# Letting the third layer's first tile in before the attention has ended, and running the last heads and the last batch's norm among its steps

## The chip, the cores and the metric

The kernel runs on one core of one Trainium2 chip. Times are device microseconds (us) of one launch. The kernel before took 1101.1 us (median of three runs, 1098.54 to 1103.89). The engines are named as in the profile: PE is the TensorE matrix engine, PEld its weight loads, DVE the VectorE, ACT the ScalarE, POOL the GpSimd, SP the engine that only issues DMAs.

## The reference

Four batches of 512 tokens with 128 features pass through a macaron block: half a step of a two-layer transformer, a causal attention with 16 heads, and the second half step of the same transformer.

```python
y = norm(x); y = layers(y)          # two layers, windowed attention + gated MLP
x = x + 0.5 * y
x = x + attention(norm(x))          # 16 heads, causal, over the 512 tokens
y = norm(x); y = layers(y)          # the same two layers again
x = x + 0.5 * y
# a layer, for each batch of 4 tiles of 128 tokens:
q, k, v = split(shift(y) @ wqkv);  q, k = rotary(l2norm(q)), rotary(l2norm(k))
y = y + softmax(mask(q @ k.T)) @ v @ wo      # each 64 tokens see 128 keys
y = y + (a * gelu(g)) @ w2          # a, g from norm(shift(y)) @ w1
```

The text numbers the layers 0, 1 (before the attention) and 2, 3 (after it); "the third layer" is layer 2.

## The kernel before, in words

Each engine's program is written out by hand, in order, and semaphores tie the engines together. Nothing is scheduled by a tool: an instruction stands where the Python code issues it, and an engine takes its instructions strictly in that order.

*The layers.* A layer works on 16 tiles of 128 tokens (4 batches of 4). `step(L, b, j)` is one tile's turn on an engine, and a step works on up to five tiles at once, each a stage further: the products q, k, v of tile t0, the rotation and transposes of t1, the scores and softmax of t2, the transposed probabilities and their product with v of t3, the projection of t4. On DVE the chain through a step is `normalise` (line 1212, q and k scaled by their norms, read from PSUM), then `rotate` (1226, times the cosine, both operands in SBUF), while POOL multiplies by the sine (1567, two instructions, both operands in SBUF); the sums 1237 (DVE) and 1580 (POOL) free PE's transposes (598).

*The attention.* The 64 (batch, head) pairs are taken two at a time in 32 units of work, in 36 rounds. In a round PE makes the untransposed scores of unit r (line 800, DVE takes their row maxima), the transposed scores of unit r-4 (818), which ACT turns into exponentials (1126, 1129), POOL zeroes what lies above the diagonal (1654, 1657), and in three slots the odd jobs: the transposed maxima (765), the product with the values of two older units (`pv`, 775), their transposition into token order (`o`, 781), the heads of a batch put together (`y`, 786) and projected (`project`, 789). From round 32 on there are no untransposed scores left, and rounds 32 to 35 hold only the last four units' transposed scores and slots.

*Between the attention and the third layer* stands a tail, written out (922 to 931 on PE, 1175 to 1182 on ACT, 1535 to 1537 on DVE): the last `pv`, `o`, `y` and `project`, and around them the norm of the four batches. A batch's norm is a product that takes the mean off (864, `centre`), its square (1038), a product that averages it (868), a logarithm and an exponential that give one over the deviation (1025, 1029), and two multiplications on DVE into `yT` (1310, 1311, `block_norm`). The norms of batches 0 to 2 don't depend on the last heads; that of batch 3 does. In the tail SP also loads the q, k, v weights again and POOL makes their low parts again (1673); both copies are still in SBUF from the first half.

```python
            slot(*TAIL[0])
            for b in range(3):
                norm_centre(b, 9)
            slot(*TAIL[1])
```

Of the kernel before, what the change touches and what calls it, by code (L numbers as in the profile page):

```python
# [112 lines left out]
def macaron(nc, x, W_attn, b_attn, W_proj, b_proj, wqkv, q_scale, k_scale, wo, ln_g, ln_b,  # L113
# [6 lines left out]
    with ctx:  # L120
# [145 lines left out]
        w_again = sem("w_again")  # L266
# [43 lines left out]
        w2_done = sem("w2_done")  # L310
        y_ready = sem("y_ready")
# [53 lines left out]
        def stages(L, b, j, live):  # L365


            return [(L, b, j) if live else None] + [tile(L, b, j, k) if live or j < k else None
                                                   for k in range(1, 5)]

# [124 lines left out]
        def _(sp):  # L495
# [63 lines left out]
        def _(pe):  # L559
            mm, tr = nc.tensor.matmul, nc.tensor.transpose  # L560

            def q_product(t):
                (L, b, j), n = t, num(t)
                pe.wait_ge(h_ready, n + 1)
                if isinstance(b, int) and n in (0, 16, 32):
                    pe.wait_ge(w_split, n // 16 + 1)
                if isinstance(b, int) and n == 0:
                    pe.wait_ge(vecs_done, 1)
# [19 lines left out]
            def qk_transposes(t):  # L588
# [3 lines left out]
                if isinstance(b, int) and n in (0, 32):  # L592
                    pe.wait_ge(hn_done, L // 2 * SECOND_NORM + 4)
# [109 lines left out]

            def step(L, b, j, live=True):
# [12 lines left out]
                if t0 is not None:  # L717
                    kv_products(t0)
                if mlp_due:
                    mlp_variance(t4)  # L720
                if t1 is not None:
                    qk_transposes(t1)
                if mlp_due:
# [137 lines left out]

            def norm_centre(b, wait_x):
# [74 lines left out]
        def _(act):  # L937
# [37 lines left out]
            def q_upper(t):  # L975
# [4 lines left out]
                else:  # L980
                    act.wait_ge(sc_done, n)
                A(qz[64:128, 1::2, :], tr_ps[64:128, 0:512].rearrange("p (h n) -> p h n", h=4),
# [73 lines left out]
            def step(L, b, j, live=True):  # L1056
# [9 lines left out]
                if t0 is not None:  # L1066
                    squares(t0)
                if mlp_due:
# [8 lines left out]
                if t0 is not None:  # L1077
                    norms_of_heads(t0)
                    v_evict(t0)
                if mlp_due:  # L1080
                    mlp(t4)

            def slot(what, n):
# [27 lines left out]
                if what == "y":  # L1111
                    act.wait_ge(m_ytt, n + 1)
                    A(yaT, bank, ACT.Copy).then_inc(m_ya, 1)

# [51 lines left out]
            for r in range(ROUNDS):  # L1166
                work = slots(r)
                for i in range(3):
                    if LAG <= r < PAIRS + LAG:
                        exp_unit(r - LAG, i)  # L1170
                    if work[i] is not None:
# [3 lines left out]
            slot(*TAIL[0])  # L1175
# [528 lines left out]
```

## Time and profile before

| | us |
|---|---|
| median of 3 runs | 1101.1 (1098.54 to 1103.89) |
| the profiled execution | 1101.54 |
| its span | 1099.8 |
| PE busy | 952.7 (87%) |
| DVE busy | 812.8 (74%) |
| ACT busy | 675.7 (61%) |
| POOL busy | 483.9 (44%) |
| mean granted clock of PE | 0.945 |

The span is the time from the first to the last instruction; 1.74 us of the execution lie outside it. A busy share is an average over stages: in the long stages PE is near 93% busy, and the stretch between the attention and the third layer is where it is not. The granted clock is the share of 2.4 GHz that PE got; in any short stretch it is either 1.00 (2.4 GHz) or 0.50 (1.2 GHz), and a value between them is a mean over both.

### The profile page before, as it was taken

The numbers are of one execution on the slowest core, as the hardware profiler recorded it, in microseconds if no ns is written. First come the engines' busy times: TensorE is split into PE (matmuls) and PEld (weight loads), VectorE is DVE, ScalarE is ACT, GpSimd is POOL, SyncE is SP. The second block draws the span as 40 slices with busy tenths as digits, with TensorE's granted clock in tenths as the row PEclk, the third lists the DMA queues.
The fourth block names the chain that finished last, engine by engine and source line by source line (L and its number), as shares of the span: only waits on it lengthen the run. The fifth ranks groups of instructions, "written<-read, shape, count | busy, mean of one in ns | idle before, by whom it ended". The sixth has DMA issues, their size and how long they took to land. (4 is left out here: it accounts for less than half of the span.)

```text
span 1099.8 us, 23349 instructions
## 1 busy us (share of the span) xinstructions
PE 952.7 (87%) x8135; PEld 642.5 (58%) x8135; DVE 812.8 (74%) x1365; ACT 675.7 (61%) x1839; POOL 483.9 (44%) x483
## 2 busy tenths in 40 slices
PE   6679999989999986789989977889999999999965
PEld 4556767676676745234445533676766767676652
DVE  4788879797787964476878734887887978788752
ACT  3457667767766754235665554567777667777742
POOL 3455546354554632221433234573745436364510
PEclk8789999999999989768999998899999999999997
DMA  7001001010100100202202010010001001000110
GB/s 221 22 20 31 19 19 24 17 27 21 30 19 19 29 10 11 86 21 68 64 27 88 3 59 10 21 30 20 19 19 29 21 21 30 20 19 19 29 30 19
DMA packets 30475, 36.03 MB, mean 33 GB/s; under 512 B 5527, under 2 KB 21191, under 8 KB 30407
## 3 DMA queue, kind: packets, MB, share of 16 engines
q1 hardware_dynamic: 28935, 34.62, 12.0%
q8 instruction: 39, 0.64, 0.2%
q10 hardware_dynamic: 1152, 0.52, 0.2%
q14 instruction: 29, 0.24, 0.1%
q0 software_dynamic: 320, 0.01, 0.0%
HBM read 7.68 MB, written 1.05 MB: 8 GB/s over the span
## 5 line engine op out<-in xcount | busy, mean ns | idle before, releaser
L1001 ACT ACTIVATE arena<-PS,arena 128x128 f32<-128x128 f32 x512 | 180.4, 378 | 147.1 <-DVE arena L1255 146.9
L1567 POOL TENSOR_TENSOR arena<-arena,sinT 128x512 f32<-128x512 f32 x128 | 188.3, 1493 | 186.6 <-DVE arena L1212 186.6
L1586 POOL TENSOR_TENSOR arena<-arena 128x1024 f32<-128x1024 f32 x64 | 121.5, 1898 | 71.3 <-DVE arena L1263 71.3
L621 PE MATMUL PS<-arena 128*64 128x128 f32 x1024 | 129.3, 281 | 14.1 <-DVE arena L1247 12.4
L621 PEld LDWEIGHTS PS<-arena 128*64 128x64 f32 x1024 | 114.9, 141 | 44.8 <-issue 40.5
L1580 POOL TENSOR_TENSOR arena<-arena 128x256 f32<-128x256 f32 x64 | 69.5, 1086 | 147.6 <-DVE arena L1226 143.5
L623 PE MATMUL PS<-arena 128*64 128x128 f32 x1024 | 130.6, 283 | 0.0
L623 PEld LDWEIGHTS PS<-arena 128*64 128x64 f32 x1024 | 114.8, 141 | 0.0
L1001 ACT ACTIVATION_READ_ACCUMULATOR arena<-PS,arena 128x1 f32 x512 | 110.8, 216 | 0.0
L598 PE MATMUL PS<-C,arena 128*128 128x128 f32 x512 | 69.7, 280 | 36.5 <-POOL arena L1580 28.4
L579 PE MATMUL PS<-wqkv_s,h_in 128*128 128x512 f32 x192 | 90.2, 470 | 11.8 <-DVE h_in L1194 8.1
L1255 DVE TENSOR_REDUCE arena<-PS 128x4 f32<-128x512 f32 x128 | 84.3, 684 | 15.5 <-PE PS L623 14.1
L598 PEld LDWEIGHTS PS<-C,arena 128*128 128x128 f32 x512 | 57.3, 143 | 64.3 <-POOL arena L1580 33.6
L1212 DVE TENSOR_TENSOR arena<-PS,arena 128x1024 f32<-128x1024 f32 x64 | 78.3, 1223 | 18.4 <-ACT arena L973 18.2
L1226 DVE TENSOR_TENSOR arena<-arena,cosT 128x1024 f32<-128x1024 f32 x64 | 87.2, 1362 | 0.7
L1126 ACT ACTIVATE arena<-PS 128x1024 f32<-128x1024 f32 x64 | 65.0, 1024 | 33.0 <-PE PS L818 32.4
L1200 DVE TENSOR_REDUCE arena<-arena 128x16 f32<-128x1024 f32 x64 | 76.2, 1191 | 9.1 <-ACT arena L955 9.1
L800 PE MATMUL PS<-arena 72*128 72x128 bf16 (+3 forms) x256 | 66.7, 326 | 16.5 <-DVE arena L1471 7.3
L652 PE MATMUL PS<-arena 128*64 128x64 f32 x2048 | 73.7, 225 | 7.9 <-ACT arena L1011 2.8
L581 PE MATMUL PS<-wqkv_s,h_in 128*128 128x512 f32 x192 | 78.5, 409 | 0.0
L580 PE MATMUL PS<-wq_low,h_in 128*128 128x512 f32 x192 | 78.3, 408 | 0.0
L955 ACT ACTIVATE arena<-PS 128x1024 f32<-128x1024 f32 x64 | 66.8, 1044 | 18.4 <-PE PS L581 17.7
(154 smaller groups left out, 2098.7 us busy)
## 6 DMA issues: line engine op xcount, KB each, us to landing
arena<-arena SPq DMA_DIRECT2D x128, 128.0 KB, 2.3
arena<-nsq SPq DMA_DIRECT2D x72, 128.0 KB
arena<-in_L_ffn_wqkv_dram SPq DMA_DIRECT2D x4, 768.0 KB, 5.7
out_dram<-arena SPq DMA_DIRECT2D x4, 256.0 KB, 2.3
arena<-constants_dram SPq DMA_DIRECT2D x1, 768.0 KB, 7.2
arena<-arena SPq DMA_DIRECT2D x48, 4.0 KB, 1.9
w_s<-in_L_ffn_w_dram SPq DMA_DIRECT2D x1, 682.0 KB, 8.0
arena<-in_L_attn_x_dram ACTq DMA_DIRECT2D x8, 64.0 KB, 3.3
```

The source lines that it names most:

```text
L579: mm(out, hi, w_hi, start=True, stop=False)
L580: mm(out, hi, w_lo, start=False, stop=False)
L581: return mm(out, lo, w_hi, start=False, stop=True)
L598: last = tr(tr_ps[:, i * 128:(i + 1) * 128], qr[:, i * 128:(i + 1) * 128], ident)
L621: mm(o[0:64].rearrange("p (a c) -> p a c", a=2), qz[:, h, 0:64], split, start=False, stop=h % 4 == 3)
L623: last = mm(o[64:128], qz[:, h, 64:128], keys, start=False, stop=h % 4 == 3)
L1001: last = A(p_s[:, k, h, :], sc_ps[:, h * 128:(h + 1) * 128], ACT.Exp, bias=nmax[:, k, h:h + 1], accum_out=den[:, k, h:h + 1])
L1212: V.tensor_tensor(qn.rearrange("p (g d) -> p g d", d=DH), qk_ps.rearrange("p (g d) -> p g d", d=DH), rn.rearrange("p (g o) -> p g o", o=1) ...
L1226: V.tensor_tensor(rc.rearrange("p (c h d) -> p c h d", c=2, h=HEADS), qn.rearrange("p (c h d) -> p c h d", c=2, h=HEADS), cosT[:, L % 2, j ...
L1255: V.reduce_max(nmax[:, k, h], PS[:, 3 + half, :].rearrange("p (h n) -> p h n", h=4), AX, negate=True).then_inc(max_done if half else maxlo ...
L1567: last = P.tensor_tensor(rs[:, 512 * c:512 * c + 512].rearrange("p (h a d) -> p h a d", h=HEADS, a=2), swapped, sinT[:, L % 2, j, c, :].re ...
L1586: P.tensor_tensor(p_s[:, k, :, :], p_s[:, k, :, :], rden[:, k, :].rearrange("p (h o) -> p h o", o=1).broadcast_to((128, HEADS, 128)), ALU. ...
```

## The change

Four things are done together.

- The norms of batches 0, 1 and 2 move from the tail into rounds 32, 33 and 34, one batch a round (`early_norm`): `centre` at the round's head in PSUM bank 5, the mean in bank 6, the square and the deviation between ACT's exponentials, `block_norm` on DVE at the round's end. Each `centre` after the first waits for the `block_norm` of the batch before, since both use bank 5.
- The tail is gone. The third layer's step 0 follows the last transposed scores (and waits for the last exponential). The last `pv`, `o`, `y` and `project` and batch 3's norm run inside steps 0, 1 and 2 (`last_heads`, `last_tokens`, `last_batch`, `last_deviation`). For batch 3's norm ACT copies the centred values into `hc` in SBUF, and DVE's `block_norm` reads them there and not in PSUM.
- POOL's last masking and the zeroing of the layer's buffers move behind the first `high_part` (the first tile's input) in step 0.
- The second load of the weights and their second split are dropped.

```diff
-            sp.wait_ge(m_pv, 4 * BATCH - 4)
-            for l in range(LAYERS):
-                sp.dma_start(wq_in[:, l, :], wqkv[l]).then_inc(w_again, 16)
...
+            def last_heads(j):
+                if j == 0:
+                    slot(*TAIL[0])
+                    slot(*TAIL[1])
+                if j == 1:
+                    slot(*TAIL[2])
+                if j == 2:
+                    pe.wait_ge(x_ready, 12)
+                    mm(o_ps, centre, xT[:, 3, :], start=True, stop=True).then_inc(cen_done, 1)
+            def last_tokens(j):
+                if j == 1:
+                    slot(*TAIL[3])
+                if j == 2:
+                    pe.wait_ge(csq_done, SECOND_NORM + 4)
+                    mm(o_ps, mean, nsq[:, 3, :], start=True, stop=True).then_inc(var_done, 1)
...
+            def early_norm(b, kind):
+                if kind == 0:
+                    pe.wait_ge(x_ready, 9 + b)
+                    pe.wait_ge(m_max, 5 * PAIRS)
+                    if b:
+                        pe.wait_ge(hn_done, SECOND_NORM + b)
+                    mm(PS[:, 5, :], centre, xT[:, b, :], start=True, stop=True).then_inc(cen_done, 1)
+                if kind == 3:
+                    pe.wait_ge(csq_done, SECOND_NORM + b + 1)
+                    if b:
+                        pe.wait_ge(lnr_done, SECOND_NORM + b)
+                    mm(PS[:, 6, :], mean, nsq[:, b, :], start=True, stop=True).then_inc(var_done, 1)
...
+                    if kind == "scores" and PAIRS <= r < PAIRS + 3:
+                        early_norm(r - PAIRS, i)
...
-            slot(*TAIL[0])
-            for b in range(3):
-                norm_centre(b, 9)
-            slot(*TAIL[1])
-            for b in range(3):
-                norm_mean(b, SECOND_NORM)
-            slot(*TAIL[2])
-            slot(*TAIL[3])
-            norm_centre(3, 9)
-            norm_mean(3, SECOND_NORM)
...
+            def early_norm(b, i):
+                if i == 0:
+                    act.wait_ge(cen_done, SECOND_NORM + b + 1)
+                    A(nsq[:, b, :], PS[:, 5, :], ACT.Square).then_inc(csq_done, 1)
+                if i == 2:
+                    log_deviation(SECOND_NORM + b, PS[:, 6, :], b)
+                    inverse_deviation(SECOND_NORM + b, b)
+            def last_batch(j):
+                if j == 0:
+                    slot(*TAIL[0])
+                if j == 1:
+                    slot(*TAIL[2])
+                if j == 2:
+                    act.wait_ge(cen_done, q + 1)
+                    A(hc[:, :], o_ps, ACT.Copy).then_inc(hc_copied, 1)
+                    A(nsq[:, 3, :], o_ps, ACT.Square).then_inc(csq_done, 1)
...
-                bank = CENTRE_BANK[b]
-                V.tensor_tensor(yT[0:64, b, 0:SEQ], PS[0:64, bank, :], rstd[0:64, b, :], ALU.mult)
+                c = PS[:, CENTRE_BANK[b] if q < SECOND_NORM else 5, :] if q < SECOND_NORM + 3 else hc
+                V.tensor_tensor(yT[0:64, b, 0:SEQ], c[0:64, :], rstd[0:64, b, :], ALU.mult)
...
+                if opens(L, b) and j == 0:
+                    slot(*TAIL[1])
+                if opens(L, b) and j == 1:
+                    slot(*TAIL[3])
+                if opens(L, b) and j == 2:
+                    dve.wait_ge(hc_copied, 1)
+                    block_norm(SECOND_NORM + 3, 3)
...
+                if PAIRS <= r < PAIRS + 3:
+                    block_norm(SECOND_NORM + r - PAIRS, r - PAIRS)
...
+                if opens(L, b) and j == 0:
+                    drop_later_keys(PAIRS - 1)
+                    high_part((2, 0, 1))
+                    pool.wait_ge(m_st, 3 * PAIRS)
+                    pool.wait_ge(m_pv, 4 * BATCH)
+                    zero_layers()
+                    return
...
-            pool.wait_ge(w_again, 16 * LAYERS)
-            P.tensor_tensor(wq_low[:, :, :].bitcast(FR), wq_in, wqkv_s[:, :, :], ALU.subtract).then_inc(w_split, 1)
```

PE at the end of round 32 and in round 33, before: behind the four transpositions of `o` (781) stand the transposed scores (818) alone.

```order
L781 MATMUL PS<-C,arena 128x128 [waits m_osb]
L781 MATMUL PS<-C,arena 128x128 x3
L818 MATMUL PS<-arena 128x512 [waits m_exp]
L818 MATMUL PS<-arena 128x384
L818 MATMUL PS<-arena 128x128
```

PE at the same place in the change (811 is `o`, 848 the transposed scores, 899 `centre`, 904 the mean):

```order
L811 MATMUL PS<-C,arena 128x128 [waits m_osb]
L811 MATMUL PS<-C,arena 128x128 x3
L899 MATMUL PS<-xT,C 128x512 [waits hn_done,m_max,x_ready]
L848 MATMUL PS<-arena 128x512 [waits m_exp]
L848 MATMUL PS<-arena 128x384
L848 MATMUL PS<-arena 128x128
L848 MATMUL PS<-arena 128x512 [waits m_exp]
L848 MATMUL PS<-arena 128x384
L848 MATMUL PS<-arena 128x128
L904 MATMUL PS<-nsq,C 128x512 [waits lnr_done,csq_done]
L848 MATMUL PS<-arena 128x256 [waits m_exp]
```

A `centre` that waits for DVE (`hn_done`) now stands ahead of the round's first scores, and a mean that waits for ACT's square (`csq_done`) ahead of its last ones.

PE between the attention and the third layer's first product, before (775 is the last `pv`, 786 `y`, 789 `project`, 579 the first product):

```order
L775 MATMUL PS<-arena 32x128 x4
L864 MATMUL PS<-xT,C 128x512 [waits x_ready] x3
L781 MATMUL PS<-C,arena 128x128 [waits m_osb]
L781 MATMUL PS<-C,arena 128x128 x3
L868 MATMUL PS<-nsq,C 128x512 [waits csq_done] x3
L786 MATMUL PS<-C,arena 128x128 [waits m_yt]
L786 MATMUL PS<-C,arena 128x128 x3
L789 MATMUL PS<-arena,wpT 128x512 [waits m_ya]
L864 MATMUL PS<-xT,C 128x512 [waits x_ready]
L868 MATMUL PS<-nsq,C 128x512 [waits csq_done]
L579 MATMUL PS<-wqkv_s,h_in 128x512 [waits qn_done,w_split,v_ready,h_ready,lnr_done]
```

PE in step 0 of the third layer in the change, from the last of its nine products (585) to the first of step 1 (583; 805 is the last `pv`):

```order
L585 MATMUL PS<-wqkv_s,h_in 128x512
L805 MATMUL PS<-arena 32x512 [waits m_vp,m_causal,m_yt]
L805 MATMUL PS<-arena 32x512 x3
L805 MATMUL PS<-arena 32x384 x4
L805 MATMUL PS<-arena 32x256 x4
L805 MATMUL PS<-arena 32x128 x4
L811 MATMUL PS<-C,arena 128x128 [waits m_osb]
L811 MATMUL PS<-C,arena 128x128 x3
L583 MATMUL PS<-wqkv_s,h_in 128x512 [waits v_ready,qn_done,h_ready]
```

The last `pv` and `o` stand behind the first tile's products and ahead of the second's; `y`, `project`, `centre` and the mean stand further on, one or two a step.

DVE from the first tile's `normalise` to its `rotate`, before: batch 3's norm (1310, 1311) reads PSUM.

```order
L1212 TENSOR_TENSOR arena<-PS,arena 128x1024 [waits rotc_done,rots_done,r_done]
L1310 TENSOR_TENSOR yT<-PS,rstd 64x512 [waits rstd_done]
L1311 TENSOR_TENSOR yT<-PS,rstd 64x512
L1314 ISA [waits hn_done]
L1226 TENSOR_TENSOR arena<-arena,cosT 128x1024 [waits kr_done,qr_done,qn_done]
```

DVE from the third tile's `normalise` (1273) to its `rotate` (1287) in the change; 1318 are the row maxima of the second tile's scores.

```order
L1273 TENSOR_TENSOR arena<-PS,arena 128x1024 [waits rotc_done,rots_done,r_done]
L1373 TENSOR_TENSOR yT<-hc,rstd 64x512 [waits rstd_done,hc_copied]
L1374 TENSOR_TENSOR yT<-hc,rstd 64x512
L1377 ISA [waits hn_done]
L1318 TENSOR_REDUCE arena<-PS 128x4 [waits exp_done,sclo_done]
L1318 TENSOR_REDUCE arena<-PS 128x4 [waits sc_done]
L1287 TENSOR_TENSOR arena<-arena,cosT 128x1024 [waits kr_done,qr_done,qn_done]
```

Batch 3's norm has moved from the first tile to the third, stands ahead of row maxima there, and reads both operands in SBUF.

## Rows read from the trace of the kernel before

**Rows 1.** Windows: per stretch, engines' busy us (and instructions), then clock, DMA share, GB/s.
```profile
641.40:660.50 19.10, 11.38 (x108) 5.63 (x107) 3.34 (x11) 11.65 (x16) 7.61 (x21) 1.00 0.22 83
660.50:664.10 3.60, 3.60 (x24) 1.51 (x28) 0.00 (x0) 0.00 (x0) 3.60 (x1) 0.53 0.02 5
...
681.10:691.40 10.30, 7.27 (x22) 4.97 (x24) 7.94 (x10) 3.17 (x8) 4.26 (x4) 0.50 0.12 26
```

**Rows 2.** Timeline of PE, rounds 32 to 36: start, duration, line, shapes, [idle before <-releaser].
```profile
641.41 0.60 PE L818 MATMUL PS<-arena 75*128 75x512 bf16 x3
...
643.91 2.36 PE L775 MATMUL PS<-arena 128*32 128x512 f32 x32 [0.64 <-DVE arena L1438]
646.20 0.39 PE L818 MATMUL PS<-arena 75*128 75x256 bf16 x2
...
660.50 4.05 PE L775 MATMUL PS<-arena 128*32 128x512 f32 x32 [3.48 <-issue]
664.48 2.84 PE L864 MATMUL PS<-xT,C 128*128 128x512 f32 x6
```

**Rows 3.** Timeline of PE, the first products of the third layer, and later transposes.
```profile
676.22 0.79 PE L579 MATMUL PS<-wqkv_s,h_in 128*128 128x512 f32 x1
...
678.47 0.40 PE L581 MATMUL PS<-wqkv_s,h_in 128*128 128x512 f32 x1
682.55 0.76 PE L579 MATMUL PS<-wqkv_s,h_in 128*128 128x512 f32 x1 [3.68 <-DVE arena L1212]
...
686.10 0.63 PE L581 MATMUL PS<-wqkv_s,h_in 128*128 128x512 f32 x1
...
697.91 1.67 PE L598 MATMUL PS<-C,arena 128*128 128x128 f32 x8 [2.41 <-POOL arena L1580]
```

**Rows 4.** Timeline of ACT: score exponentials, square, a deviation's two, and head norms.
```profile
656.40 1.94 ACT L1126 ACTIVATE arena<-PS 128x1024 f32<-128x1024 f32 x2 [0.69 <-PE PS L818]
658.23 0.60 ACT L1129 ACTIVATE arena<-PS 128x512 f32<-128x512 f32 x1
...
665.64 0.60 ACT L1038 ACTIVATE nsq<-PS 128x512 f32<-128x512 f32 x1 [0.44 <-PE PS L864]
...
671.31 0.68 ACT L1025 ACTIVATE rstd<-PS,cc 128x512 f32<-128x512 f32 x1
672.02 0.63 ACT L1029 ACTIVATE rstd<-rstd 128x512 f32<-128x512 f32 x1
...
680.73 0.21 ACT L969 ACTIVATE arena<-arena 128x16 f32<-128x16 f32 x1 [1.49 <-DVE arena L1204]
```

**Rows 5.** Timeline of DVE.
```profile
641.73 0.68 DVE L1477 TENSOR_REDUCE arena<-PS 128x2 f32<-128x512 f32 x1
...
673.29 0.67 DVE L1310 TENSOR_TENSOR yT<-PS,rstd 64x512 f32<-64x512 f32 x1
673.98 0.70 DVE L1311 TENSOR_TENSOR yT<-PS,rstd 64x512 f32<-64x512 f32 x1
...
681.22 1.23 DVE L1212 TENSOR_TENSOR arena<-PS,arena 128x1024 f32<-128x1024 f32 x1 [0.33 <-ACT arena L973]
...
683.88 2.25 DVE L1226 TENSOR_TENSOR arena<-arena,cosT 128x1024 f32<-128x1024 f32 x1
...
691.37 1.23 DVE L1212 TENSOR_TENSOR arena<-PS,arena 128x1024 f32<-128x1024 f32 x1 [0.71 <-ACT arena L973]
692.51 1.45 DVE L1255 TENSOR_REDUCE arena<-PS 128x4 f32<-128x512 f32 x2
693.87 1.21 DVE L1226 TENSOR_TENSOR arena<-arena,cosT 128x1024 f32<-128x1024 f32 x1
...
711.02 1.23 DVE L1212 TENSOR_TENSOR arena<-PS,arena 128x1024 f32<-128x1024 f32 x1 [0.58 <-ACT arena L973]
```

**Rows 6.** Timeline of POOL.
```profile
667.89 0.95 POOL L1612 MEMSET arena<- 128x1024 f32 x1
...
682.53 2.52 POOL L1567 TENSOR_TENSOR arena<-arena,sinT 128x512 f32<-128x512 f32 x2 [7.20 <-DVE arena L1212]
```

More of the change, by code:

```diff
@@ L369, in stages, with opens @@
                                                    for k in range(1, 5)]
+        def opens(L, b):
+            return L == 2 and isinstance(b, int) and b == 0
         def windows(t, ahead):
@@ L981, in q_upper @@
                     act.wait_ge(sc_done, n)
+                if isinstance(t[1], int) and n == 32:
+                    act.wait_ge(zeroed, 4)
                 A(qz[64:128, 1::2, :], tr_ps[64:128, 0:512].rearrange("p (h n) -> p h n", h=4),
@@ L1174, in _ @@
                     second_part(r // 8 + 1)
-            slot(*TAIL[0])
-            for b in range(3):
-                norm_square(b, SECOND_NORM)
-            slot(*TAIL[2])
-            block_deviations(SECOND_NORM, range(3))
-            norm_square(3, SECOND_NORM)
-            block_deviations(SECOND_NORM, [3])
             layers(1)
@@ L1246, in q_lower @@
                     dve.wait_ge(sc_done, n)
+                if isinstance(t[1], int) and n == 32:
+                    dve.wait_ge(zeroed, 4)
                 V.tensor_copy(qz[0:64, 0::2, :],
@@ L1361, in step @@
                     low_part(t0)
[L1362 removed]
+                first_step = L == 0 and isinstance(b, int) and b == 0 and j == 0
                 if first_step:
[L1364 to L1369 removed]
+                    block_norm(1, 1)
+                    masks()
+                    tables(0)
                 if t2 is not None:
@@ L1533, in _ @@
                         slot(*work[i])
[L1535 to L1537 removed]
+                if PAIRS <= r < PAIRS + 3:
+                    block_norm(SECOND_NORM + r - PAIRS, r - PAIRS)
             layers(1)
@@ L1588, in normalise, with drop_later_keys @@
                                 ALU.mult).then_inc(pn_done, 1)
+            def drop_later_keys(n):
+                k = 2 * (n % 3)
+                pool.wait_ge(m_exp, 3 * (n + 1))
+                for row in range(k, k + 2):
+                    own = pe_s[:, row, 896:1024]
+                    P.affine_select(own, own, [[1, 128]], ALU.is_ge, 0.0, base=0, channel_multiplier=-1)
+                    first = pe_s[:, row, 0:128]
+                    own = bass.AP(first.tensor, first.offset, [list(first.ap[0]), [512, 3], [1, 128]])
+                    last = P.affine_select(own, own, [[0, 3], [1, 128]], ALU.is_ge, 0.0,
+                                           base=0, channel_multiplier=-1)
+                last.then_inc(m_causal, 1)
             def step(L, b, j, live=True):
@@ L1646, in second_rest @@
                 P.tensor_tensor(partb[:, 2, :, :], qkf, partb[:, 1, :, :], ALU.subtract).then_inc(m_p3, 1)
-            def drop_later_keys(n):
-                k = 2 * (n % 3)
-                pool.wait_ge(m_exp, 3 * (n + 1))
-                for row in range(k, k + 2):
-                    own = pe_s[:, row, 896:1024]
-                    P.affine_select(own, own, [[1, 128]], ALU.is_ge, 0.0, base=0, channel_multiplier=-1)
-                    first = pe_s[:, row, 0:128]
-                    own = bass.AP(first.tensor, first.offset, [list(first.ap[0]), [512, 3], [1, 128]])
-                    last = P.affine_select(own, own, [[0, 3], [1, 128]], ALU.is_ge, 0.0,
-                                           base=0, channel_multiplier=-1)
-                last.then_inc(m_causal, 1)
             first_rest(0)
@@ L1665, in _ @@
             set_slot(1)
-            for r in range(LAG, ROUNDS):
+            for r in range(LAG, ROUNDS - 1):
                 if r in (4, 10, 18):
```

44 lines of the change are left out of this document (25 added, 19 removed).

## The prediction

> **What bounds the kernel now.** I read the page's line of busy tenths first: they are eight to nine on TensorE except around the attention's two ends. Then I read the windows over the stretch between attention and third layer, and last the timelines of the four engines there, since only they show who waits for whom. In the rounds 32 to 35 and the wait behind them TensorE is busy for 11.38 of 19.10 us [rows 1]. The stretch is a chain over the engines, and two lengths of it matter. From the first transposed scores of round 32 (641.41) to the last exponential (658.83, that is 658.23 + 0.60) it is 17.4 us [rows 2, 4]. From there to the third layer's first product (676.22) it is another 17.4 us, the tail [rows 3]. Behind it the steps follow each other at a fixed pace: `normalise` starts at 681.22, 691.37 and 711.02, so 10.15 us for the first step and 9.8 for each of the next two [rows 5]. What the change wins or loses up to the fourth step is therefore kept to the end of the program; nothing behind it is altered.
>
> **The change part by part.** I add up the path with durations of the one profiled execution (1101.54 us, 0.44 above the median of the runs).
>
> *The rounds with a norm in them.* The first `centre` needs the last row maxima, which end at 642.41 (641.73 + 0.68) [rows 5]. In each round the path then goes from engine to engine, since each piece waits for the one before and the order on each engine leaves no way around it: `centre` 0.95 (a third of 2.84), scores 0.60 [rows 2], exponential 0.97 (half of 1.94), the square queued behind it 0.60 [rows 4], the mean 0.95, `pv` 2.29 (643.91 to 646.20, rounds 32 and 34 only), last scores 0.39 [rows 2], their exponential 0.60, the logarithm 0.71 (671.31 to 672.02) and exponential 0.63 of the deviation [rows 4], `block_norm` on DVE 1.39 (673.29 to 674.68) [rows 5]. Only then may the next round's `centre` start, and that round's scores are queued behind it. Round 32 takes 10.08 us so, round 33 without `pv` 7.79. In round 34 the path leaves ACT after the deviation (8.69 us) into the last unit's three exponentials, 2.43 (656.40 to 658.83) [rows 4]: 11.12. So the last exponential ends at 642.4 + 10.1 + 7.8 + 11.1 = 671.4, and the first product, which waits for it, starts then instead of at 676.22. The rounds lose 12.6 us against 658.83; the tail of 17.4 goes. Gain: **4.8 us**.
>
> *Dropped work.* The second load and POOL's subtraction (the one instruction that fills POOL from 660.5 to 664.1 [rows 1]) come to nothing: TensorE's `pv`, norm and projection run beside it, and POOL's next heavy instruction, the sine, waited 7.20 us for DVE [rows 6]. The zeroing of the layer's buffers, now behind the last `pv`, takes two memsets of 1024 columns at 0.95 and one of 512, estimated at half of that, so 2.4 us [rows 6]. It ends about when the first `normalise` does (2.3 us behind `pv`, next sum), so the sine finds POOL free. If `pv` came later than that, the sine would too.
>
> *Step 0.* Before, the first product to the end of `normalise` is 6.2 us (676.22 to 682.45). Now ACT has the copy of the last `pv` ahead of the head norms: nine products 2.65 (676.22 to 678.87) [rows 3], `pv` 2.29, copy 0.60 as the square, head norms 0.49 (680.73 to 681.22) [rows 4, 5], `normalise` 1.23: 7.26. Cost: **+1.0 us**. Batch 3's norm no longer stands before `rotate`, but that gains nothing, since `rotate` takes 2.25 us beside the sine and 1.21 where it does not wait for it [rows 5]: it ends a good 1 us behind the sine whatever stands before it.
>
> *Steps 1 and 2.* DVE's `o` (two instructions on 128 columns and fewer) and `project` (one on 512) are bounded from above by 0.68 an instruction, a pass over 512 columns, so 1.4 and 0.7 [rows 5]. Both lie under the sine's 2.52, `project` together with the row maxima's 1.45 [rows 5, 6]; without that cover they would cost up to 2.1. TensorE's `y`, `project`, `centre` and mean fall in waits such as the 2.41 ahead of the transposes [rows 3]. I count both at 0.
>
> *Step 3.* Batch 3's `block_norm` now reads both operands in SBUF, as `rotate` does, and starts just when POOL's two sine instructions do. No row shows it so. If it behaves as `rotate` did, the two engines take turns: sine 1.26, first half 0.67, sine 1.26, second half 0.70, and only then the row maxima, 1.45 [rows 5], which before ran under the sine. That is 5.3 us from `normalise` to `rotate` instead of 2.5: +2.8. If it doesn't, it is 0.6 of wait for the deviation (ACT does it last in step 2), 1.39 and 1.45, so 3.4 and +0.9. I take **+2.7**, by `rotate`'s rows, which are the nearest.
>
> *The clock.* Before, TensorE's waits of 3.48 and 3.68 us were followed by the 1.2 GHz level: granted 0.53 over the last `pv`, 4.05 us there against 2.36, and 0.50 from 681.1 to 691.4, nine products in 4.18 (682.55 to 686.73) against 2.65 [rows 1 to 3]. The change gives back little of this, as the step that ran wholly at 0.50 took 10.15 instead of 9.8: 0.3. It makes waits of its own. From its last scores (or `o`) to the next `centre` TensorE now waits some 2.7 to 3.3 us twice, the sum of exponential, deviation and `block_norm`, and about 2.4 ahead of the first product. Half clock in round 33 doubles its `centre`, mean and scores, +2.9; in round 34 these and `pv`, +4.6. Bounds: 0 and 7.5. I take **+2.9**, one of the two rounds.
>
> Sum: -4.8 + 1.0 + 2.7 - 0.3 + 2.9 = +1.5, so 1103.0 on the profile's scale and 1102.5 on the median's.
>
> **The rivals.**
>
> *A, the norms are hidden in the rounds.* If the rounds cost only TensorE's two products each, 6 x 0.95 = 5.7, the last exponential is at 664.5 and the gain 11.7; with +1.0 and +2.7 the time is 1093. For it: TensorE and DVE idle in these rounds (DVE is busy 3.34 of 19.10) [rows 1]. Against it: `centre` waits for `block_norm` and the scores stand behind `centre`, and there is no other work left in these rounds to put there.
>
> *B, slower: half clock all the way.* If the clock falls in the wait ahead of round 33's `centre` and does not come back until the second tile's products, both rounds (7.5), the nine products of step 0 (1.5) and the last `pv` (1.7) run at 1.2 GHz, and ACT waits for that `pv`: -4.8 + 1.0 + 2.7 + 10.7 = +9.6, 1110.5. It decides from the point where round 34 stays at half clock too. For it: both waits of this size before were followed by the 1.2 GHz level. Against it: the full clock was back after one stretch of 3.6 us of `pv` [rows 1], and round 34 has such a stretch. [...]
>
> *C, the first product comes no earlier.* Besides the last exponential it waits for its input, which DVE writes behind batch 2's `block_norm`: 8.69 + 1.39 into round 34, 670.3, plus a short copy and subtraction, so less than 1 us ahead of 671.4. If hand-overs that I have not counted (some thirty of them, none with a row of its own) cost 0.15 each, the 4.8 us are gone and the time is 1107.5.
>
> **How the numbers follow.** Between runs of the same kernel 1098.5 to 1103.9 was seen, so about 0.5%, 5.5 us, is what a measurement can tell from no change. My forecast with its own range (clock term 0 to 6, step 3 at +0.9 to +2.7, so 1097.5 to 1105.5) has 0.70, A 0.10, B 0.12, C 0.08. The forecast's range lies within 5.5 us of 1101.1, A is below it, B and C are above: faster 0.10, same 0.70, slower 0.20. The range that should hold 8 in 10 runs from 1097 to 1109.
>
> **What the profile after would show.** Right: `centre` of rounds 33 and 34 released by DVE's `block_norm`, TensorE idle 2.5 to 3.5 us ahead of each; the first product 29 us behind the last row maxima at full clock, 32 with one round at half (33.8 before); the second tile's products released by `normalise` as before; the two halves of batch 3's norm stretched beside the sine, and `normalise` of the fourth tile some 12 us behind the third's. Wrong: `centre` released by nothing (A); a granted clock of 0.50 from round 33 through step 0 (B); batch 3's halves at 0.67 each with the sine at 2.5 beside them (step 3 too dear); steps 1 and 2 longer than 10 us (the cover is not there).

## The result, and the profile after

The changed kernel took 1111.73 us (median of 15 runs, 1105.20 to 1115.80), the kernel before 1105.57 (15 runs on the same chip, 1098.54 to 1113.98). The ratio is 1.0048, with a 95% interval of 1.0026 to 1.0069: 2.9 to 7.6 us slower. The forecast, 1102.5 in a range from 1097 to 1109, was too low. Part of the miss is its base: it was counted from a median of three runs, 1101.1, and 15 runs of the same kernel give 4.5 us more. Counted from that base the forecast was +1.5 us in a range from -4 to +8, so the measured difference lies inside the range and above the forecast. The rest is in the forecast's terms.

The profiled execution of the change took 1111.17 us (span 1109.4, mean granted clock 0.941); before it was 1101.54 (1099.8 and 0.945). That one lies 4 us below the median of its kernel, so the 9.6 us between the two spans are more than the medians' difference. I compare the profiles by one stretch, from the end of the last row maximum (642.41 before, 641.92 after) to the start of the eighth `normalise`; behind it the steps of both kernels keep the same distance to within 0.1 us, up to the last layer's end. Each profile is one execution. The pieces of the stretch, in us:

| piece | before | forecast | after |
|---|---|---|---|
| last row maximum to first product | 33.8 | 31.9 | 34.9 |
| first product to `normalise` | 5.0 | 6.0 | 7.2 |
| second step | 10.15 | 9.85 | 10.1 |
| third step | 9.8 | 9.8 | 9.3 |
| fourth step | 9.8 | 12.5 | 14.2 |
| the next four steps | 41.6 | 41.6 | 42.7 |
| sum | 110.2 | 111.7 | 118.4 |

(A step is the time between two starts of `normalise`; the next four end at the eighth, 752.59 before and 760.33 after. The forecast's 31.9 are 29.0 and the 2.9 of its clock term. The remaining 1.4 us of the spans' difference are two groups of products at the last layer's end, 2.07 and 2.08 us where they took 1.16 and 1.13 before, less 0.5 us by which the last row maximum came earlier.)

The windows of the change over round 33, round 34 with the wait for the first product, and the fourth step; columns as in [rows 1], where the stretches of before stand at 1.00 and 0.53:

```profile
652.60:662.40 9.80, 5.61 (x13) 1.93 (x13) 1.38 (x2) 4.24 (x6) 1.50 (x4) 0.53 0.00 0
662.40:676.90 14.50, 10.89 (x57) 4.07 (x57) 2.22 (x5) 7.04 (x10) 1.92 (x6) 0.73 0.01 2
703.40:717.60 14.20, 9.74 (x93) 7.59 (x92) 10.48 (x12) 8.13 (x27) 5.82 (x5) 0.78 0.01 2
```

The granted clock was 0.53 in round 33 and 0.73 in round 34: both have stretches at 1.2 GHz, called half clock below. PE is busy for 5.61 of the 9.80 us of round 33's window; the rest is a wait of 0.75 us inside the round and the wait of 3.45 for round 34's `centre`.

The timeline of PE in rounds 32 to 34 and at the first products (899 is `centre`, 904 the mean, 805 `pv`, 583 the first product), which answers to [rows 2, 3]:

```profile
642.07 1.10 PE L899 MATMUL PS<-xT,C 128*128 128x512 f32 x2 [0.99 <-DVE arena L1543]
...
645.21 1.13 PE L904 MATMUL PS<-nsq,C 128*128 128x512 f32 x2 [1.05 <-ACT nsq L1160]
...
652.59 1.38 PE L899 MATMUL PS<-xT,C 128*128 128x512 f32 x2 [2.59 <-DVE yT L1374]
...
656.42 2.07 PE L904 MATMUL PS<-nsq,C 128*128 128x512 f32 x2 [0.75 <-ACT nsq L1160]
...
662.37 2.05 PE L899 MATMUL PS<-xT,C 128*128 128x512 f32 x2 [3.45 <-DVE yT L1374]
...
666.87 2.07 PE L904 MATMUL PS<-nsq,C 128*128 128x512 f32 x2 [0.75 <-ACT nsq L1160]
668.87 3.06 PE L805 MATMUL PS<-arena 128*32 128x512 f32 x32
...
676.86 0.50 PE L583 MATMUL PS<-wqkv_s,h_in 128*128 128x512 f32 x1 [2.46 <-DVE h_in L1255]
...
680.14 0.60 PE L585 MATMUL PS<-wqkv_s,h_in 128*128 128x512 f32 x1
680.67 2.36 PE L805 MATMUL PS<-arena 128*32 128x512 f32 x32
```

`centre` waits 2.59 and 3.45 us for `block_norm` (1374), as the forecast had it. Behind each wait the mean takes 2.07 where it took 1.13 in round 32, and `centre` 1.38 and 2.05 where it took 1.10. The nine products of step 0 run from 676.86 to 680.74, 3.9 us instead of 2.65 [rows 3].

DVE in the change (1543 last row maxima, 1273 `normalise`, 1373 and 1374 `block_norm`, here batch 3's, 1318 row maxima, 1287 `rotate`, 1298 the sums that free PE's transposes), against [rows 5]:

```profile
641.24 0.68 DVE L1543 TENSOR_REDUCE arena<-PS 128x2 f32<-128x512 f32 x1
...
684.08 1.23 DVE L1273 TENSOR_TENSOR arena<-PS,arena 128x1024 f32<-128x1024 f32 x1 [1.87 <-ACT arena L1009]
...
694.15 1.23 DVE L1273 TENSOR_TENSOR arena<-PS,arena 128x1024 f32<-128x1024 f32 x1 [0.72 <-ACT arena L1009]
...
703.42 1.22 DVE L1273 TENSOR_TENSOR arena<-PS,arena 128x1024 f32<-128x1024 f32 x1
705.22 1.33 DVE L1373 TENSOR_TENSOR yT<-hc,rstd 64x512 f32<-64x512 f32 x1 [0.57 <-ACT rstd L1067]
706.56 1.68 DVE L1374 TENSOR_TENSOR yT<-hc,rstd 64x512 f32<-64x512 f32 x1
708.36 1.29 DVE L1318 TENSOR_REDUCE arena<-PS 128x4 f32<-128x512 f32 x2
709.68 1.23 DVE L1287 TENSOR_TENSOR arena<-arena,cosT 128x1024 f32<-128x1024 f32 x1
...
711.42 1.10 DVE L1298 TENSOR_TENSOR arena<-arena 128x768 f32<-128x768 f32 x1
...
717.61 1.23 DVE L1273 TENSOR_TENSOR arena<-PS,arena 128x1024 f32<-128x1024 f32 x1 [2.15 <-ACT arena L1009]
```

In the same stretch POOL's sine (1632), against [rows 6]:

```profile
704.73 2.97 POOL L1632 TENSOR_TENSOR arena<-arena,sinT 128x512 f32<-128x512 f32 x2 [2.00 <-DVE arena L1273]
```

The halves of batch 3's norm take 1.33 and 1.68 us where batch 0 took 0.67 and 0.70, and the sine 2.97 instead of 2.52. PE's transposes of q and k (604) in the second step, and these and the product with v (658) at the end of the fourth:

```profile
690.65 1.86 PE L604 MATMUL PS<-C,arena 128*128 128x128 f32 x8 [2.52 <-POOL arena L1645]
...
712.74 1.94 PE L604 MATMUL PS<-C,arena 128*128 128x128 f32 x8 [4.46 <-DVE arena L1298]
714.60 1.98 PE L658 MATMUL PS<-arena 128*64 128x64 f32 x32
```

In the fourth step PE has waited 4.46 us for DVE, and both groups run at half clock (1.09 us for the same transposes in the third step). ACT takes that product's result ahead of the head norms, and the next `normalise` waits 2.15 us for ACT.

### The profile page after: what moved, and what is told of

It reads as the page before. It is cut to its first block and busy times, and to the rows that moved or that the text cites. A ratio compares the mean times of both kernels' runs of the same rounds, so it can differ in the third digit from the quotient of the medians.

```text
span 1109.4 us, 23356 instructions
## 1 busy us (share of the span) xinstructions
PE 957.3 (86%) x8135; PEld 642.8 (58%) x8135; DVE 815.9 (74%) x1365; ACT 675.7 (61%) x1840; POOL 472.3 (43%) x482
## 5 line engine op out<-in xcount | busy, mean ns | idle before, releaser
L1632 POOL TENSOR_TENSOR arena<-arena,sinT 128x512 f32<-128x512 f32 x128 | 185.8, 1473 | 181.0 <-DVE arena L1273 181.0
L627 PE MATMUL PS<-arena 128*64 128x128 f32 x1024 | 126.5, 277 | 14.5 <-DVE arena L1310 13.8
L627 PEld LDWEIGHTS PS<-arena 128*64 128x64 f32 x1024 | 112.3, 139 | 45.1 <-issue 43.6
L1645 POOL TENSOR_TENSOR arena<-arena 128x256 f32<-128x256 f32 x64 | 67.2, 1050 | 151.0 <-DVE arena L1287 147.3
L629 PE MATMUL PS<-arena 128*64 128x128 f32 x1024 | 127.7, 279 | 0.0
L629 PEld LDWEIGHTS PS<-arena 128*64 128x64 f32 x1024 | 112.3, 139 | 0.0
L1287 DVE TENSOR_TENSOR arena<-arena,cosT 128x1024 f32<-128x1024 f32 x64 | 89.6, 1400 | 0.6
```

The lines of the kernel that those rows point to most:

```text
L627: mm(o[0:64].rearrange("p (a c) -> p a c", a=2), qz[:, h, 0:64], split, start=False, stop=h % 4 == 3)
L629: last = mm(o[64:128], qz[:, h, 64:128], keys, start=False, stop=h % 4 == 3)
L1287: V.tensor_tensor(rc.rearrange("p (c h d) -> p c h d", c=2, h=HEADS), qn.rearrange("p (c h d) -> p c h d", c=2, h=HEADS), cosT[:, L % 2, j ...
L1632: last = P.tensor_tensor(rs[:, 512 * c:512 * c + 512].rearrange("p (h a d) -> p h a d", h=HEADS, a=2), swapped, sinT[:, L % 2, j, c, :].re ...
```

## The experiments

All ratios are to the kernel before, run beside each kernel on the same chip (its medians were 1100.3 to 1104.6), from five rounds. "Stretch" is the one above: 110.2 us before, 118.4 in the change. A time or a ratio is from all the runs of a kernel; a stretch and its rows are from one execution.

**Spare products ahead of the waiting centres.** Two ahead of round 33's `centre`, three ahead of round 34's, into the free PSUM bank 7.

```diff
                     if b:
+                        pe.wait_ge(m_yt, 14)
+                        for _ in range(2 + b - 1):
+                            mm(PS[:, 7, :], centre, xT[:, b, :], start=True, stop=True)
                         pe.wait_ge(hn_done, SECOND_NORM + b)
```

> The change, with two spare products (0.95 us each at full clock) into the free bank 7 ahead of the centre of round 33 that waits, and three ahead of that of round 34. They add work and remove none. Theory (half clock in rounds 33 and 34 is the term that was too small, and TensorE's waits bring it): the granted clock stays at 1.00 there, round 33 takes 7.8 to 8.3 us (9.8 in the change), round 34 11 to 12 (14.3), the first product comes 30 to 31 us behind the last row maxima (34.9), 4 to 5 us faster than the change. Rival (the rounds are long by hand-overs, or the clock falls all the same): at half clock the spare products take 1.9 us each and end after block_norm; the first product comes at 34.9 or up to 3 us later, 0 to 3 us slower than the change.

Measured: 1104.08 us, ratio 1.0008 (0.9984 to 1.0032); first product 29.9 us behind the last row maximum, stretch 113.0. Windows over rounds 32 to 34, and PE's `centre` (902 here) of rounds 33 and 34 and the first product:

```profile
640.20:650.90 10.70, 8.31 (x54) 3.48 (x54) 3.01 (x9) 4.72 (x7) 2.92 (x8) 1.00 0.01 1
650.90:658.70 7.80, 5.85 (x20) 2.33 (x19) 1.38 (x2) 4.24 (x6) 1.50 (x4) 1.00 0.00 0
658.70:670.20 11.50, 7.49 (x57) 3.31 (x57) 2.22 (x5) 7.04 (x10) 1.92 (x6) 1.00 0.01 2
```

```profile
650.86 1.07 PE L902 MATMUL PS<-xT,C 128*128 128x512 f32 x2
...
658.67 1.12 PE L902 MATMUL PS<-xT,C 128*128 128x512 f32 x2 [0.78 <-DVE yT L1377]
...
670.16 0.47 PE L583 MATMUL PS<-wqkv_s,h_in 128*128 128x512 f32 x1 [2.45 <-DVE h_in L1258]
```

Work was added, and the rounds became 5.0 us shorter: 10.48, 7.81 and 11.49 (650.86, 658.67 and 670.16, from 640.38), all at 1.00, where the change took 10.52, 9.78 and 14.49. The theory holds.

**Spare products in the fourth step, and both together.** Three such products into bank 7 ahead of the fourth step's transposes.

```diff
+                if j == 3:
+                    pe.wait_ge(lnr_done, SECOND_NORM + 4)
+                    for _ in range(3):
+                        mm(o_ps, centre, xT[:, 3, :], start=True, stop=True)
```

> The change, with three spare products (0.95 us each) into the free bank 7 ahead of the fourth step's transposes, where TensorE waits 4.46 us for DVE. DVE still reads hc and 1/deviation in SBUF beside the sine. Theory (of the 4.4 us that the fourth step costs in the change, 2.7 are the turns of DVE and POOL, and the rest is the half clock behind the wait): transposes and products with v take 1.1 us each again (1.94 and 1.98), batch 3's halves stay at 1.3 and 1.7, from the third tile's normalise to the fourth's 12.4 to 12.8 us (14.2 in the change, 9.8 before); 1.5 us faster than the change. Rival (the step is long by DVE's work alone): 14.2 us as in the change.

Measured: 1109.0, ratio 1.0039 (1.0019 to 1.0059); stretch 115.3. DVE (1277 third and fourth `normalise`, 1377 and 1378 the norm) and PE (604 transposes, 658 product with v) there:

```profile
702.91 1.22 DVE L1277 TENSOR_TENSOR arena<-PS,arena 128x1024 f32<-128x1024 f32 x1
704.71 1.32 DVE L1377 TENSOR_TENSOR yT<-hc,rstd 64x512 f32<-64x512 f32 x1 [0.57 <-ACT rstd L1071]
706.05 1.69 DVE L1378 TENSOR_TENSOR yT<-hc,rstd 64x512 f32<-64x512 f32 x1
...
715.42 1.22 DVE L1277 TENSOR_TENSOR arena<-PS,arena 128x1024 f32<-128x1024 f32 x1 [0.46 <-ACT arena L1013]
```

```profile
712.23 1.07 PE L604 MATMUL PS<-C,arena 128*128 128x128 f32 x8 [1.87 <-DVE arena L1302]
713.23 1.15 PE L658 MATMUL PS<-arena 128*64 128x64 f32 x32
```

12.51 us at a granted clock of 1.00, with the norm as long as in the change and PE's two groups at 1.07 and 1.15: of the 4.4 us that the fourth step costs in the change, the turns of DVE and POOL are 2.7 and half clock 1.7. The next four steps also took 41.5 us again, as before (see the last section). In time alone it can't be told from the change.

> The change with all the spare products together: two and three ahead of the waiting centres of rounds 33 and 34, three ahead of the fourth step's transposes. Theory (without its half clock the change is what the other terms of the forecast say, -4.8 + 1.0 + 2.7 = -1.1 us): first product 30 us behind the last row maxima, fourth step 12.5 us, 0.998 to 1.001 of the kernel before. Rival (the two gains don't add, or the change has another cost): 1.003 or more.

Measured: 1101.60, ratio 1.0023 (1.0009 to 1.0038), between the two expectations; stretch 111.0 us, in pieces 29.9, 8.2, 9.3, 9.5, 12.5 and 41.6. So the change without most of its half clock costs 0.8 us more than before by the profile, and 1.0 to 4.2 by the ratio, not 1.1 less; step 0, which got no spare products, took 8.2 at a granted clock of 0.67. That the two gains add up is shown by the stretch alone: the ratio is no lower than with the first spare products only (1.0008), and the intervals overlap.

**Batch 3's 1/deviation in PSUM.** ACT writes it to the bank whose mean it has read.

```diff
-                    pe.wait_ge(lnr_done, SECOND_NORM + 4)
+                    pe.wait_ge(hn_done, SECOND_NORM + 4)
...
-                inverse_deviation(SECOND_NORM + 3, 3)
+                act.wait_ge(lnr_done, SECOND_NORM + 4)
+                A(o_ps, rstd[:, 3, :], ACT.Exp, scale=-0.5).then_inc(rstd_done, 1)
...
+                r = o_ps if q == SECOND_NORM + 3 else rstd[:, b, :]
... and r in place of rstd in the two multiplications
```

> The change, with one operand of batch 3's block_norm moved: ACT's last exponential of the deviation writes to the PSUM bank whose mean it has read, so block_norm reads hc in SBUF and 1/deviation in PSUM. The same instructions otherwise. Theory (DVE and POOL take turns when both read two operands in SBUF): the two halves take 0.7 us each again (1.33 and 1.68 in the change), the sine beside them 2.5 (2.97), TensorE's wait ahead of the fourth step's transposes falls from 4.46 to about 2.5 and with it the half clock of the transposes and products behind it; from the third tile's normalise to the fourth's 11 to 12 us instead of 14.2, and the kernel 2 to 3 us faster than the change (1.002 to 1.003 of the kernel before). Rival (DVE simply has 1.4 us more to do there and waits for the deviation): that stretch stays at 13 to 14.2 and the time at 1.005.

Measured: 1109.37, ratio 1.0040 (1.0012 to 1.0069). DVE from the norm to the fourth `normalise` (1274; the third at 701.47), and POOL's sine:

```profile
703.23 0.68 DVE L1375 TENSOR_TENSOR yT<-hc,PS 64x512 f32<-64x512 f32 x1 [0.54 <-ACT PS L1180]
703.93 0.69 DVE L1376 TENSOR_TENSOR yT<-hc,PS 64x512 f32<-64x512 f32 x1
...
712.74 1.23 DVE L1274 TENSOR_TENSOR arena<-PS,arena 128x1024 f32<-128x1024 f32 x1 [0.91 <-ACT arena L1009]
```

```profile
702.77 2.53 POOL L1634 TENSOR_TENSOR arena<-arena,sinT 128x512 f32<-128x512 f32 x2 [2.09 <-DVE arena L1274]
```

0.68 and 0.69 beside a sine of 2.53: the two engines don't take turns when one operand is in PSUM. The step takes 11.27 us, as expected, and the stretch 116.3. The time misses the expected 1.002 to 1.003 (the interval holds it), and why is open. In this profile the first product came 36.3 us behind the last row maximum, 1.4 later than the change's, in code that is the same: round 33's `centre` took 2.05 (1.38 in the change) and round 34's `pv` 3.76 (3.06). What half clock costs in the rounds differs between executions, then. But this execution was one of the kernel's fastest, 1104.55 us, so it doesn't explain the median.

**The rounds.** Three kernels take the early norms apart: the banks by turns, another order in the round, and both.

```diff
-                        pe.wait_ge(hn_done, SECOND_NORM + b)
-                    mm(PS[:, 5, :], centre, xT[:, b, :], ...
+                        pe.wait_ge(lnr_done, SECOND_NORM + b)
+                    mm(PS[:, 5 + b % 2, :], centre, xT[:, b, :], ...
... the mean likewise in bank 6 - b % 2, behind hn_done; ACT and DVE read the same banks
```

> The change, with the early norms' centred values and means in banks 5 and 6 by turns: centre of batch 1 and 2 waits for the logarithm of the batch before (bank of its mean) and no longer for its block_norm; the mean waits for block_norm instead. Theory (the rounds are a chain, and the bank is the link that makes TensorE wait): the waits ahead of the two centres, 2.59 and 3.45 us, fall by about 2 us each (the exponential 0.63 and block_norm 1.39); the first product comes 30 to 31 us behind the last row maxima at the change's clock (34.9 there), 26 if the shorter waits leave the full clock; 4 to 9 us faster than the change, 0.997 to 1.001 of the kernel before. Rival (ACT or the scores' own waits set the rounds): the waits move to the mean, the first product stays at 34 or later, no gain.

Measured: 1103.11, ratio 0.9985 (0.9957 to 1.0013), first product 29.5 us behind, stretch 111.0. The waits ahead of `centre` are 0.50 and 1.35 us. Behind the first, round 33 ran at full clock (`centre` 1.10, mean 1.12); behind the second, round 34 still ran at half clock (2.04 and 2.08, `pv` 3.65). The time is as expected, the first product a little earlier than the 30 to 31 us expected at the change's clock.

```diff
-                    if kind == "scores" and PAIRS <= r < PAIRS + 3:
-                        early_norm(r - PAIRS, i)
+                    if kind == "scores" and PAIRS <= r < PAIRS + 3 and i == 3:
+                        early_norm(r - PAIRS, 0)
                     if kind == "transposed" and r >= LAG:
                         st_unit(r - LAG, i)
+                    if kind == "transposed" and PAIRS <= r < PAIRS + 3 and i == 2:
+                        early_norm(r - PAIRS, 3)
... on ACT, the square
-                if i == 0:
+                if i == 1:
```

> The change with the other order in the rounds (the first two transposed scores, then centre, the product with the values, the last scores, the mean; the square behind the second exponential), but with one bank for all three centres, which still wait for the block_norm before. Theory (the order is what counts; the bank then costs only the 2.0 us of exponential and block_norm once or twice): first product 22 to 24 us behind the last row maxima (19.5 with both edits, 29.5 with the banks alone, 34.9 in the change), 0.991 to 0.995 of the kernel before. Rival (both are needed, since a waiting centre still holds the product with the values and the last scores, and half clock follows): 27 us or more.

This one ran after the run with both edits. Measured: 1097.93, ratio 0.9971 (0.9953 to 0.9989); first product 24.2 us behind. It lies just past the expected 22 to 24, since `centre` waited 1.65 and 2.09 us for `block_norm` and round 34's `pv` ran in part at half clock (3.47); the time missed the expected 0.991 to 0.995, the stretch is 107.3.

Both edits:

> The change with two banks by turns for the early norms, as in the run with alternating banks, and another order in the round: TensorE issues a round's first two transposed scores, then centre, the product with the values, the last scores and then the mean; ACT takes the square behind the round's second exponential. Theory (what made the rounds long is that the scores stood behind a centre that waits): the exponentials run while DVE and ACT finish the norm, and the first product comes 21 to 25 us behind the last row maxima (34.9 in the change, 29.5 with alternating banks alone), 0.991 to 0.995 of the kernel before. Rival (ACT's own queue sets the rounds, or half clock takes it back): 28 us or more, no faster than with alternating banks, 0.9985.

Measured: 1093.00 (six runs), ratio 0.9898 (0.9861 to 0.9935), and first product 19.5 us behind: both a little better than expected. The stretch is 100.9. PE's `centre` of the three rounds and the first product:

```profile
641.30 1.08 PE L899 MATMUL PS<-xT,C 128*128 128x512 f32 x2
...
647.00 1.08 PE L899 MATMUL PS<-xT,C 128*128 128x512 f32 x2
...
651.60 1.10 PE L899 MATMUL PS<-xT,C 128*128 128x512 f32 x2
...
660.09 0.47 PE L583 MATMUL PS<-wqkv_s,h_in 128*128 128x512 f32 x1 [2.38 <-DVE h_in L1257]
```

No `centre` has a wait ahead of it any more. The first two rounds take 5.7 and 4.6 us; to the first product the order gave 10.7 us, the banks another 4.7.

**The norms out of the rounds.** Three centres and three means behind the last transposed scores, the last heads still among the steps.

```diff
+            pe.wait_ge(m_exp, 3 * PAIRS)
+            for b in range(3):
+                norm_centre(b, 9)
+            for b in range(3):
+                norm_mean(b, SECOND_NORM)
             layers(1)
... and ACT's and DVE's part of these norms, moved likewise
```

> The change, with the norms of batches 0 to 2 taken out of the rounds and put together behind the last transposed scores (three centres, three means, as before the change), block_norm of batches 1 and 2 at the head of the first step; the last heads and batch 3's norm stay among the steps. Theory (the gain lies in the last heads' move alone; one norm a round costs more than it hides): the first product comes 24 to 27 us behind the last row maxima (34.9 in the change, 33.8 before), 8 to 10 us faster than the change, 0.995 to 0.998 of the kernel before. Rival (the rounds hide the norms, and only their clock is bad): 31 us or more, less than 4 us faster than the change.

Measured: 1098.38, ratio 0.9933 (0.9908 to 0.9959); stretch 106.9. PE's three centres, three means and the first product (last row maximum: 641.43):

```profile
659.32 2.84 PE L908 MATMUL PS<-xT,C 128*128 128x512 f32 x6 [1.86 <-ACT arena L1198]
662.00 2.74 PE L912 MATMUL PS<-nsq,C 128*128 128x512 f32 x6
666.73 0.47 PE L583 MATMUL PS<-wqkv_s,h_in 128*128 128x512 f32 x1 [1.99 <-ACT rstd L1066]
```

25.3 us to the first product, as expected; the time is a little better than the expected 0.995 to 0.998. The change without its early norms (the last heads and batch 3's norm among the steps, POOL's moved work, the dropped load) makes the kernel faster by itself; a norm a round, in the order it was given, takes that back and more.

**The weights' second load alone**: the kernel before without it and without POOL's subtraction.

```diff
-            pool.wait_ge(w_again, 16 * LAYERS)
-            P.tensor_tensor(wq_low[:, :, :].bitcast(FR), wq_in, wqkv_s[:, :, :], ALU.subtract).then_inc(w_split, 1)
... and SP's loads, and PE's wait for the split
```

> The kernel before, without the second load of the weights and without POOL's subtraction behind it; nothing else is changed. Theory (the prediction's zero): both lie beside the last product with the values, the norm and the projection; ratio 1.000, first product at 33.8 us behind the last row maxima as before. Rival (the subtraction holds POOL's zeroing and DVE's or SP's work): up to 2 us faster, and the first product earlier by as much.

Measured: 1103.57, ratio 1.0004 (0.9971 to 1.0038). No difference is seen in time, but one of 3 us either way would not be seen either. The first product came 35.4 us behind the last row maximum, not 33.8, so the theory missed there: round 34's `pv` (772 here) ran at half clock in this execution; in the profile of the kernel before it took 2.36, behind a wait of 1.50.

```profile
651.10 4.05 PE L772 MATMUL PS<-arena 128*32 128x512 f32 x32 [1.49 <-issue]
```

PE's instructions in that round are the same in both kernels. One execution of each doesn't show whether the edit moved the clock or the kernel before does this too in some executions.

**Order, banks and PSUM together.**

> That order and the alternating banks together with batch 3's 1/deviation in PSUM. Theory (the two losses of the change, the rounds and the fourth step, are apart and add up): first product 21 to 25 us behind the last row maxima and the fourth step 11.3 us (14.2 in the change), 0.988 to 0.993 of the kernel before, 13 to 18 us faster than the change. Rival (half clock or the pace of later steps takes back what the second edit gives): no faster than the order alone.

Measured: 1091.97, ratio 0.9881 (0.9849 to 0.9913), 1.2% faster than the kernel before; first product 19.5 us behind, fourth step 11.8 us, stretch 97.6 (100.9 without the PSUM edit). Its median is the lowest here, but its interval overlaps that of order and banks alone. Of the 3.3 us between the stretches 2.0 are the PSUM edit's, in the fourth step (13.9 to 11.8). Another 1.6 lie in step 0 (7.2 to 5.6 us from first product to `normalise`), whose code is the same in both: here its nine products ran at full clock, 2.28 us against 3.53. Of the ten profiles with this step 0 eight took 7.2 us, one 8.2 and only this one 5.6.

```profile
659.60 0.47 PE L583 MATMUL PS<-wqkv_s,h_in 128*128 128x512 f32 x1 [2.38 <-DVE h_in L1258]
...
661.49 0.39 PE L585 MATMUL PS<-wqkv_s,h_in 128*128 128x512 f32 x1
```

## Why the prediction was wrong, step by step

- *The rounds*: right at full clock. Forecast 10.08, 7.79 and 11.12; with the clock held by spare products 10.48, 7.81 and 11.49. The first product came 29.9 us behind the last row maximum instead of 29.0; about 0.4 us of hand-overs in each of the two rounds with `pv` and 0.2 ahead of the first `centre` are the difference. Rival C had these, but larger: 4.8 us where 0.9 were measured.
- *The clock*: this is the step that failed. I took +2.9, "one of the two rounds". Both ran with half clock, 34.9 - 29.9 = 5.0 us; that is inside the bounds I gave for them (0 to 7.5). The profile with the spare products in the fourth step alone, where the rounds are as in the change, also gives 5.0, the one with PSUM 6.4. What the bounds left out lies behind them: step 0's nine products (+1.2, which I had put only into rival B), and the fourth step's transposes and product with v (+1.7, in no rival), because I priced that step's new wait as DVE's time and did not ask what a wait of 4.5 us would do to TensorE.
- *Rival B* (+9.6 us) was nearer than the forecast (+1.5) by the stretch, 8.2 us longer; by the ratio, 2.9 to 7.6 us, neither was hit. Its course was another: the last `pv` of step 0 ran at full clock, 2.36. The Trainium skill, "TensorE: Matmul & The Clock Gate", section "HAM oscillation — how this bites in real kernels", describes a matmul kernel in which each wait for a DMA is long enough for the clock to fall, so that every burst behind one starts cold. Here the waits are for other engines, and this holds in part only: products behind five of them ran in part at 1.2 GHz (round 33, round 34, step 0, the second step's transposes with 1.86 us, the fourth step), while the first product of step 0, behind a wait of 2.46, still began at full speed (0.50). With order and banks, behind a wait of 2.38, the nine products took 3.53 in one kernel and, at full clock, 2.28 in the other (with PSUM), so the length of that one wait doesn't decide it.
- *Step 0*: +1.0 for the copy of `pv` ahead of the head norms; measured +2.2. In the run with order, banks and PSUM together, where this step ran at full clock, it is +0.6 (5.6 us from the first product to `normalise`, 5.0 before): the 2.65 of the forecast [rows 3] were counted from a start at which the product before still ran, and 2.28 is what the nine take. By that, half clock costs 1.6 here, of which 1.2 come on top of the forecast.
- *Steps 1 and 2*: forecast 0 for their new work, and -0.3 for clock given back in step 1; measured -0.1 and -0.6. Step 1 passed the sign "longer than 10 us" (10.07, at a granted clock of 0.83), but not for lack of cover: it took 9.3 in the run with all the spare products.
- *Step 3*: the turns of DVE and POOL were right in mechanism and size: 12.51 us with the clock held, 12.5 forecast, and gone when one operand is in PSUM. The Trainium skill, "SBUF — State Buffer", section "SBUF: two separate sides", has this as a lock between a GpSimd instruction that reads SBUF and a DVE instruction with two SBUF inputs; the run with PSUM agrees (0.68 instead of 1.33).
- *Dropped work*: 0, not contradicted, but the run for it can't exclude 3 us.
- *Later steps*: forecast 0, as "nothing behind it is altered"; measured +1.2 over the next four; see the last section.

Sum of the misses: 2.1 (rounds' clock), 0.9 (hand-overs), 1.2, 1.7, 1.2, and -0.3 in the second and third steps, 6.8 us; the rounded sums of the table differ by 6.7. What the second and third steps gave back beyond the forecast was luck. There are small slips in the recorded sums, too: +1.5 on 1101.1 is 1102.6, rival B's +9.6 is 1110.7, and the bounds give 1097.9 to 1105.7.

## What to carry to other kernels

Before moving a chain of small dependent steps into a loop's last rounds, write down what stands behind each new wait on the engine that issues in order: here the cost was not the norm but the scores queued behind a `centre` that waited, and putting them ahead and giving the chain a second buffer turned +0.5% into -1.0%. Price every new wait on TensorE twice, once as time and once at half clock for what follows it, wherever it stands; spare products in the wait are a cheap way to see which of the two it was. And move only what is on the path: the change without its early norms gave 0.7%.

## What the runs showed of the hardware that I had not expected

Adding five products made the kernel faster by 0.4% (ratio 1.0008 instead of 1.0048, intervals just overlapping; in the profile 5.0 us in the rounds, where the granted clock stayed at 1.00).

A step of the layer has two paces. In the change three steps in a row took 10.1 to 10.25 us, in the run with spare products in the fourth step 9.7 to 9.9 in the same place. The rows differ in when DVE's `rotate` arrives beside the sine. In the change (1287; `normalise` ended at 718.84) and in the other run (1291; it ended at 716.64):

```profile
720.40 2.24 DVE L1287 TENSOR_TENSOR arena<-arena,cosT 128x1024 f32<-128x1024 f32 x1
```

```profile
717.96 1.26 DVE L1291 TENSOR_TENSOR arena<-arena,cosT 128x1024 f32<-128x1024 f32 x1
```

```profile
719.05 2.50 POOL L1632 TENSOR_TENSOR arena<-arena,sinT 128x512 f32<-128x512 f32 x2 [4.21 <-DVE arena L1273]
```

```profile
716.87 3.50 POOL L1636 TENSOR_TENSOR arena<-arena,sinT 128x512 f32<-128x512 f32 x2 [2.52 <-DVE arena L1277]
```

1.32 us behind the end of `normalise`, `rotate` gets in ahead of the sine's second half (1.26, and the sine is stretched to 3.50); 1.56 us behind, it comes too late and waits out the second (2.24, sine 2.50). The order repeats in each of the next two steps. The two go together in all twelve profiles: behind the fourth `normalise` `rotate` starts after 1.31 to 1.32 us in eight of them, and the next four steps take 41.5 to 41.6 us; it starts after 1.56 to 1.92 in four (the change, the first spare products, PSUM, the other order alone), and they take 42.7. That this order is what costs the 1.2 us is not shown: no run tested it alone, and in the fourth step of the kernel before `rotate` came too late as well (1.47, 2.20 us) in a step of 9.8.
